# An eight-core fused block of RWKV, two mixtures of experts and attention: the RWKV phase's loads, operands and order of work are rearranged

### What does this kernel compute?

```python
xx = shifted(x) - x
xxx = x + xx * time_maa_x
m = tanh(xxx @ time_maa_w1).reshape(Bc, Tc, 5, 32)
m = einsum('btfe,fec->fbtc', m, time_maa_w2)
xw, xk, xv, xr, xg = (x + xx * (maa[f] + m[f]) for f in range(5))
r, k, v = xr @ W_r, xk @ W_k, xv @ W_v
g = silu(xg @ W_g)
w = time_decay + tanh(xw @ time_decay_w1) @ time_decay_w2
# scan over time, per head: S <- S * exp(-exp(w_t)) + k_t v_t ; y_t = r_t (S_before + u k_t v_t)
y = wkv6(r, k, v, w, u)
yn = group_norm(y) * ln_gamma + ln_beta      # 16 heads of 8 channels
return yn * g @ W_o
```

### What was edited?

- Each transfer of the mixing weights has a semaphore of its own, the weights come as two transfers, and the columns (a 128x10 tile of per-channel constants) are issued first. Each engine waits for what it reads.
- The LoRA products of the second half move behind the spread products of slot 4 of the first front.
- In the first half VectorE adds `xT` to `mixed`, and TensorE makes one product per projection.
- `decay` is written to PSUM (in `ps_s` and `ps_y`) instead of SBUF; the centred sums move to other banks.
- The first scan step stands ahead of the gate; in the second half's scan the centring, the bonus and `ruk` move to other steps, and three filler products of zeros instead of two stand in each of seven steps.
- Of the eight subtractions of the experts' weights two move into the scan steps of the second half, and two into the next phase.
- The four layer norms share one set of semaphores.

```diff
+class Mixing:
+    W_FIRST = 800
...
+    def load(self, sp, aps):
+        w, sel, first = aps["rwkv_weights"], aps["selections"], self.W_FIRST
+        sp.dma_start(self.columns[:], aps["columns"]).then_inc(self.columns_landed, 16)
+        sp.dma_start(self.w[:, 0:first], w[:, 0:first]).then_inc(self.loras_landed, 16)
+        sp.dma_start(self.w[:, first:], w[:, first:]).then_inc(self.weights_landed, 16)
+        sp.dma_start(self.spread[:], sel[:, 64 + 3 * P:64 + 7 * P]).then_inc(self.spread_landed, 16)
+        sp.dma_start(self.sums[:], sel[:, 0:64 + 3 * P]).then_inc(self.sums_landed, 16)
...
-        decay = sb("decay", [P, 2, HT])
...
-        ps_centred, ps_mean = [ps_y, ps_m[0]], [ps_s, ps_m[1]]
-        ps_lora = [ps_p, ps_v]
+        decay = [ps_s[:, 0:HT], ps_y[:, 0:HT]]
+        ps_centred, ps_mean = [ps_p[0], ps_m[0]], [ps_p[1], ps_m[1]]
+        ps_lora = [[ps_p[0][:, 0:HT], ps_p[1][0:32, 0:HT]], [ps_y[:, 0:HT], ps_y[0:32, HT:T]]]
...
 TensorE
             def project(b, f):
...
-                mm(out, w[:, start:start + width], xT[:, cols(b, 1)], start=True, stop=False)
-                pe.wait_ge(mixed_ready, b * 5 + f + 1)
-                mm(out, w[:, start:start + width], mixed[:, b, f, :], start=False, stop=True).then_inc(prod_done, 1)
+                if b:
+                    mm(out, w[:, start:start + width], xT[:, cols(b, 1)], start=True, stop=False)
+                    pe.wait_ge(mixed_ready, b * 5 + f + 1)
+                else:
+                    pe.wait_ge(whole_ready, f + 1)
+                mm(out, w[:, start:start + width], mixed[:, b, f, :], start=(b == 0), stop=True).then_inc(prod_done, 1)
...
             def chunk(b):
                 if b:
                     spread_v(b, 0)
-                    pe.wait_ge(act_free, 2 * BY_ACT)
                 for n in range(SLOTS):
...
                     if b == 0 and n == 6:
+                        sums_wait()
                         sum_ruk(0)
                         sum_four(0, 0)
+                    if b == 0 and n == 7:
+                        pe.wait_ge(mixed_ready, 2 * 5)
+                        keep_busy(nc, ps_m[0], quiet, 2)
+                    if b and n == 0:
+                        pe.wait_ge(state_ready, J)
                     if b and n == 1:
+                        sum_ruk(1)
                         sum_four(0, 1)
                     if b and n == 2:
-                        sum_ruk(1)
                         centre(0)
+                    if b and n == 3:
                         add_bonus(0)
...
                     if b and n < 7:
-                        keep_busy(nc, ps_p[0], quiet, 2)
+                        keep_busy(nc, ps_s, quiet, 3)
...
-            loads.wait(pe)
-            pe.wait_ge(prepared, 1)
-            for b in range(2):
-                loras(b)
+            pe.wait_ge(loads.loras_landed, 16)
+            loras(0)
             for slot in range(FRONT_SLOTS):
+                if slot == 1:
+                    pe.wait_ge(loads.weights_landed, 16)
                 front(0, slot)
                 if slot == 4:
                     spread_v(0, 0)
                     spread_v(0, 1)
+                    loras(1)
...
 GpSimd
             for n in range(J - 1):
                 weigh(1, n)
-            for n in (4, 5, 6):
-                splits.low(pool, n)
+                if n in (1, 3):
+                    splits.low(pool, 4 + n // 2)
             following.on_pool(pool, 0)
-            splits.low(pool, 7)
             following.on_pool(pool, 1)
...
 VectorE
+                    if b == 0:
+                        v.wait_ge(mixed_ready, n + 1)
+                        tt(mixed[:, 0, f, :], mixed[:, 0, f, :], xT[:, cols(0, 1)], ALU.add).then_inc(whole_ready, 1)
...
-                nc.vector.tensor_tensor_scan(state[:, n, cols(b, 1)], decay[:, b, :], kv[:, (b * J + n) % 3, :], before,
+                nc.vector.tensor_tensor_scan(state[:, n, cols(b, 1)], decay[b], kv[:, (b * J + n) % 3, :], before,
...
                 for n in range(J):
-                    if n + 1 < J:
-                        advance(b, n + 1)
-                    scan(b, n)
-                    if n == 1:
-                        weigh_key(b)
+                    if b or n:
+                        if n + 1 < J:
+                            advance(b, n + 1)
+                        scan(b, n)
+                    if b == 0 and n == 1:
+                        weigh_key(0)
                     if b == 0 and n < FRONT_SLOTS:
                         front(1, n)
+                    if b == 0 and n == 7:
+                        weigh_key(1)
...
-            loads.wait(v)
+            v.wait_ge(loads.columns_landed, 16)
...
                 if slot == 5:
                     advance(0, 0)
+                    advance(0, 1)
+                    scan(0, 0)
                 front(0, slot)
...
 the next phase, on GpSimd (late_lows=2)
+            for n in range(experts.PIECES - late_lows, experts.PIECES):
+                experts.low(pool, n)
```

More of the change, by code:

```diff
@@ L123, in wait, with __init__, sb @@
         engine.wait_ge(self.landed, self.full)
+class Mixing:
+    W_FIRST = 800
+    def __init__(self, nc, ctx):
+        def sb(name, shape):
+            return ctx.enter_context(nc.sbuf_tensor(f"mixing_in_{name}", shape, F32))
+        self.w, self.columns = sb("w", [P, 1632]), sb("columns", [P, 10])
+        self.sums, self.spread = sb("sums", [P, 64 + 3 * P]), sb("spread", [P, 4 * P])
+        self.columns_landed, self.loras_landed, self.weights_landed, self.sums_landed, self.spread_landed = (
+            ctx.enter_context(nc.semaphore(f"mixing_{name}_landed"))
+            for name in ("columns", "loras", "weights", "sums", "spread"))
+    def load(self, sp, aps):
[5 more added lines that the diff above has]
+        sp.dma_start(self.sums[:], sel[:, 0:64 + 3 * P]).then_inc(self.sums_landed, 16)
 class Rows:
@@ L144, in load_first @@
 def load_first(sp, aps, rows, mixing):
-    sel = aps["selections"]
     for half in range(2):
@@ L150, in load_first @@
     sp.dma_start(rows.ident[:], aps["ident"]).then_inc(rows.ident_loaded, 16)
-    mixing.load(sp, aps["rwkv_weights"], aps["columns"], sel[:, 0:64 + 3 * P], sel[:, 64 + 3 * P:64 + 7 * P])
+    mixing.load(sp, aps)
 def load_rest(sp, aps, rows, sums, experts, attention):
-    sel = aps["selections"]
     sp.dma_start(rows.codes[:], aps["codes"]).then_inc(rows.rest_loaded, 16)
@@ L160, in load_rest, with __init__ @@
     attention.load(sp, aps["attn_weights"], aps["attn_consts"], aps["attn_columns"])
+class NormSignals:
+    def __init__(self, nc, ctx):
+        self.taken, self.settled, self.variance_ready, self.rstd_ready, self.normed = (
+            ctx.enter_context(nc.semaphore(f"norm_{name}")) for name in ("taken", "settled", "variance_ready", "rstd_ready", "normed"))
 class Norm:
-    def __init__(self, nc, ctx, phase, rows):
+    TAKEN, SETTLED, VARIANCE, RSTD, NORMED = TC, 4, 4, 2, TC
+    def __init__(self, nc, ctx, phase, rows, signals, number):
         def sb(name, shape):
             return ctx.enter_context(nc.sbuf_tensor(f"{phase}_{name}", shape, F32))
-        def sem(name):
-            return ctx.enter_context(nc.semaphore(f"{phase}_{name}"))
+        self.number = number
         self.nc, self.x, self.minus_half = nc, rows.x, rows.minus_half
@@ L183, in __init__, with wait_normed @@
         self.xn = rows.xn
[L185 to L189, removed]
+        self.taken, self.settled, self.variance_ready = signals.taken, signals.settled, signals.variance_ready
+        self.rstd_ready, self.normed = signals.rstd_ready, signals.normed
+    def wait_normed(self, engine, t):
+        engine.wait_ge(self.normed, self.number * self.NORMED + t)
     def wait_statistics(self, engine, t):
-        engine.wait_ge(self.taken, t + 1)
+        engine.wait_ge(self.taken, self.number * self.TAKEN + t + 1)
     def take(self, t, rows):
@@ L201, in join @@
         even, odd = self.stats[:, ts, 0:3], self.stats[:, ts, 3:6]
-        v.wait_ge(self.taken, (half + 1) * HTC)
+        v.wait_ge(self.taken, self.number * self.TAKEN + (half + 1) * HTC)
         self.nc.vector.tensor_tensor(self.sums[:, ts, :], even, odd, ALU.add)
@@ L208, in square_gap @@
         ts = slice(half * HTC, (half + 1) * HTC)
-        v.wait_ge(self.settled, 2 * half + 1)
+        v.wait_ge(self.settled, self.number * self.SETTLED + 2 * half + 1)
         self.nc.vector.scalar_tensor_tensor(self.gap_square[:, ts], self.gap[:, ts], 0.25, self.gap[:, ts], ALU.mult,
@@ L217, in finish @@
         ts = slice(half * HTC, (half + 1) * HTC)
-        v.wait_ge(self.settled, 2 * half + 2)
+        v.wait_ge(self.settled, self.number * self.SETTLED + 2 * half + 2)
         self.nc.vector.tensor_tensor(self.var_eps[:, ts], self.inner[:, ts], self.gap_square[:, ts],
@@ L247, in on_pool @@
         ts = slice(half * HTC, (half + 1) * HTC)
-        pool.wait_ge(self.variance_ready, 2 * half + 1)
```

(65 more changed lines are left out.)

### What did one profiled run look like?

The page is one execution under the profiler, slowest core; times in us unless marked ns, Lnnn a source line. Parts: engine busy times, 40 slices in busy tenths (PEclk is TensorE's granted clock), DMA queues, the critical chain, the costliest instruction groups (busy, mean ns, idle before and its releaser), DMA issues. The chain is left out here.

```text
span 215.6 us, 3246 instructions; the slowest of 8 cores (210.5 to 215.6 us)
## 1 busy us (share of the span) xinstructions
PE 184.1 (85%) x1227; PEld 115.1 (53%) x1227; DVE 141.3 (66%) x307; ACT 104.2 (48%) x164; POOL 69.1 (32%) x77
## 2 busy tenths in 40 slices
PE   7459999879996979879797888888979987979965
PEld 2124755444755768557342355556645454858744
DVE  4232389877984753995477898988761056664991
ACT  2112426732142598901298621657664730689801
POOL 1110046772860557441410000133141302537610
PEclk9967999978999999979999999999999999999999
DMA  4896000000000009300000000000000000008301
GB/s 92 257 341 242 0 3 2 0 0 0 0 3 2 0 5 253 137 3 0 0 0 0 0 3 0 3 0 3 0 3 5 0 0 3 0 3 251 140 0 49
DMA packets 3711, 9.71 MB, mean 45 GB/s; under 512 B 944, under 2 KB 1776, under 8 KB 3440
## 3 DMA queue, kind: packets, MB, share of 16 engines
q1 hardware_dynamic: 3696, 9.52, 14.2%
HBM read 9.22 MB, written 0.29 MB: 44 GB/s over the span
## 5 line engine op out<-in xcount | busy, mean ns | idle before, releaser
L1663 POOL TENSOR_TENSOR moe_hidden_low<-moe_hidden,moe_hidden_high 128x512 fp32r<-128x512 f32 x16 | 26.0, 1626 | 27.7 <-ACT moe_hidden L1630 27.6
L1195 ACT ACTIVATE attn_probs<-attn_ps_b 128x1024 f32<-128x1024 f32 (+1 forms) x24 | 20.8, 882 | 12.0 <-PE attn_ps_b L1009 11.5
L1282 POOL TENSOR_SCALAR_AFFINE_SELECT attn_probs<-attn_probs 128x512 f32<-128x512 f32 x16 | 10.0, 635 | 48.8 <-ACT attn_probs L1195 48.8
L1305 DVE TENSOR_REDUCE attn_maxima<-attn_ps_a 128x2 f32<-128x768 f32 (+6 forms) x23 | 21.3, 943 | 1.8 <-PE attn_ps_a L996 1.5
L1737 DVE TENSOR_TENSOR moe_hidden_low<-moe_hidden,moe_hidden_high 128x512 fp32r<-128x512 f32 x16 | 13.2, 822 | 11.3 <-ACT moe_hidden L1630 11.2
L655 POOL TENSOR_TENSOR rwkv_rs<-rwkv_recept,rwkv_state 128x256 f32<-128x256 f32 x15 | 11.2, 753 | 26.5 <-DVE rwkv_state L733 26.5
L1629 ACT ACTIVATE moe_hidden_high<-moe_ps_h 128x1024 fp32r<-128x1024 f32 x16 | 16.4, 1024 | 6.1 <-PE moe_ps_h L1553 6.1
L1630 ACT ACTIVATE moe_hidden<-moe_ps_h 128x1024 f32<-128x1024 f32 x16 | 16.3, 1020 | 0.0
L1570 PE MATMUL moe_ps_y<-moe_hidden_low,experts_w_high 128*128 128x512 f32 x32 | 10.8, 420 | 4.3 <-DVE moe_hidden_low L1737 4.2
L1548 PE MATMUL moe_ps_h<-moe_x_high,experts_w_high 128*128 128x512 f32 x32 | 13.0, 405 | 1.0 <-DVE moe_x_high L1743 1.0
L1724 DVE TENSOR_TENSOR moe_early_y<-moe_early_y,moe_gate_all 128x512 f32<-128x512 f32 x12 | 11.2, 944 | 3.6 <-DMA moe_gate_all<-moe_gates 3.6
(11 more groups left out here) (299 smaller groups left out, 443.2 us busy)
## 6 DMA issues: line engine op xcount, KB each, us to landing
moe_gate_all<-moe_gates SPq DMA_DIRECT2D x8, 512.0 KB, 7.2
experts_in_w<-in_w SPq DMA_DIRECT2D x2, 1024.0 KB, 11.2
mixing_in_w<-in_rwkv_weights SPq DMA_DIRECT2D x1, 816.0 KB, 6.4
sums_in_centred<-in_centred_sums SPq DMA_DIRECT2D x1, 512.0 KB, 8.3
attention_in_w<-in_attn_weights SPq DMA_DIRECT2D x1, 384.0 KB, 12.0
attention_in_consts<-in_attn_consts SPq DMA_DIRECT2D x1, 320.0 KB, 12.1
x_rows<-in_x SPq DMA_DIRECT2D x2, 128.0 KB, 2.3
mixing_in_spread<-in_selections SPq DMA_DIRECT2D x1, 256.0 KB, 8.5
```

The source lines that it names most:

```text
L1195: fn(probs[:, g % BUFFERS, 2 * pair:2 * pair + 2, at:at + width], banks(("scores", n))[:, :, 0:width], ACT.Exp, scale=SCALE).then_inc(exp_ ...
L1305: last = nc.vector.tensor_reduce(by_row[:, g % 2, t, 2 * pair:2 * pair + 2 * units, MAX_ROW], out[:, :, at:at + (t + 1) * P], AX_X, ALU.max)
L1663: nc.gpsimd.tensor_tensor(hidden_low[:, h, T:], hidden[:, h, T:], hidden_high[:, h, T:].bitcast(F32), ALU.subtract).then_inc(low_ready[1], 1)
```

### What were the times without the change?

| what | value |
|---|---|
| time, median of 3 runs | 220.08 us (218.11 to 232.26) |
| the profiled execution's own time | 217.56 us |
| span of its slowest core (all: 210.5 to 215.6) | 215.6 us |
| busy TensorE, VectorE, ScalarE, GpSimd | 184.1, 141.3, 104.2, 69.1 us |
| first transpose of the next phase on TensorE | 66.09 us |
| first projection input / first scan / last scan of the RWKV phase start at | 17.64 / 28.53 / 55.37 us |

### What did the forecast say?

The prediction took the start of the first phase as bound by loads. Its terms, 5 + 2.5 + 1 + 2 + 3 - 1 - 0.5 = 12 us off about 218.5, gave 206.5 us, range 202 to 211.

### Did it help?

Run time went down by 4.8%.

| | before | after |
|---|---|---|
| median of all runs | 220.61 us (218.11 to 232.26, 4 runs) | 213.38 us (209.29 to 217.75, 4 runs) |
| the profiled execution's own time | 217.56 us | 209.34 us |
| span of its slowest core (all cores) | 215.6 us (210.5 to 215.6) | 207.6 us (203.4 to 207.6) |
| first transpose of the next phase, slowest core | 66.09 us | 56.59 us |

The ratio is 0.9524, 95% interval [0.9367, 0.9682]: faster. The other two runs after took 209.34 and 209.29 us.

A forecast was written before the change was run, and what follows sets the result against it.

The forecast's parts named there:

- the wait: Start of the first phase: VectorE's 5.08 us idle until the last of four transfers lands would go, 5 us off.
- the half clock: TensorE's LoRA products, 13.39 to 17.64 us at clock 0.50: only the first half's, at full clock, 2.5 us less.
- the single product: First half's projections: one product each saves TensorE five products, each waits for an extra addition; 1 us gained.
- the scans: Scans stretched from 0.68 to 1.63 us beside GpSimd: decay in PSUM and two subtractions leaving the phase save 2 us.
- the dealt centring: Second half: VectorE's 3.11 us wait for a spread product behind TensorE's centring goes when dealt over the steps, 3 us.
- The second half's LoRA products behind the first front: Second half's LoRA products return later, before the last projection: 1 us back; leaving the start was within 2.5 us less.
- the late subtractions: Weight subtractions moved later, together with the extra filler products: a cost of 0.5 us.
- All that the phase gains comes off the whole: First of four phases, 66 of 215.6 us: nothing later overlaps it, so its earlier end shortens the whole.
- The way in which the time would not have fallen: Additions' gaps drop TensorE to half clock through both halves, giving back 12 us: 219 us; chance 0.04 within 2%.

### Why was the prediction right, and where its steps were not?

The forecast was 206.5 us, 202 to 211, faster; the kernel took 209.3 us (ratio 0.9524). The direction and the first cause hold. The saving, put at 12 us, was 8.2 us between the profiled executions and 10.5 by the mean of the runs before. (The base of 218.5 lies below the mean, 219.1, of the two runs named for it.) In the sum of 12 us the wait was sized right, the half clock too small, and the single product, the scans and the dealt centring too large. That the total came so near is partly luck: these errors partly cancel.

**Main cause.** Before, each engine waited for all transfers of the mixing weights, and TensorE, five microseconds without a product, went on at half clock (0.50 from 12.07 to 17.64 us). With only the waits split and the transfers reordered, and scans, projections and centring as before, the old kernel is at 0.9599 of its time; with only the common wait put back, the new one is at 0.995. The early start is most of the gain: by the median of the eight cores the next phase starts at 65.1 us before, at 57.4 with the waits split alone, and at 56.5 with the whole change.

**The wait, put at 5 us.** VectorE's idle time before its first subtraction fell from 5.08 to 0.86 us. The wait by itself, put back in the changed kernel with TensorE kept working through it by filler products, moves the next phase by 4.9 us (61.4 against 56.5; 4.2 by the cores whose clock never fell). This term was right.

**The half clock, put inside a term of 2.5 us for the LoRA products.** This term was mis-sized: it counted the clock only until the first mixing product. With the wait put back in the changed kernel the clock costs another 4.0 us (next phase at 65.4 without fillers, at 61.4 with them), as it stayed at 0.50 until 32 us on the slowest core; in the old kernel fillers through the wait give 2.9 us in the same measure, and 1% of the time.

The Trainium skill, in "TensorE: Matmul & The Clock Gate" (section "HAM oscillation — how this bites in real kernels"), describes this chain, a wait for a transfer that drops TensorE to its lower clock for the products behind it; the trace of the changed kernel with the wait put back agrees, with 0.52 granted from 12.07 to 17.64 us, around the end of 5.26 us of idle time, and 0.50 behind it.

**The second half's LoRA products behind the first front, 2.5 us off (with the half clock) and 1 us back.** Apart from the clock the move brought little. With the waits split and both halves' products in front, the second half's first mixed input comes at 21.9 us (median of the cores); with the whole change at 21.1. So all that the change does up to there besides the waits is worth 0.8 us. The first scan starts 2.5 us earlier (18.8 against 21.3), but the gate (the silu of the last projection), ahead of which it was moved, comes no earlier (20.7 against 20.6). The move was not run by itself.

**One product instead of two per projection in the first half, 1 us.** Nothing that shows: with two products put back the kernel took 209.5 to 209.7 us against 209.3.

**Scans that stretch, 2 us.** The mechanism was right, its place on the path was wrong. After the change no scan of the first half takes over 683 ns on the slowest core, and with the decay back in SBUF they take up to 1345, yet the next phase then starts 0.2 us later, and the way to it from the second half's first mixed input takes 35.9 us instead of 35.5. The busy times of the first half's scan steps, from the second half's first mixed input to the last scan, show why; slowest core before the change, then after it (stretch, length, TensorE, weight loads, VectorE, ScalarE, GpSimd, clock):

```profile
29.14:41.84 12.70, 12.15 (x54) 6.73 (x52) 11.47 (x23) 7.49 (x16) 8.47 (x10) 1.00 0.01 2
```

```profile
21.11:33.81 12.70, 12.11 (x53) 6.96 (x54) 9.69 (x23) 7.03 (x15) 7.62 (x9) 1.00 0.02 7
```

Both take 12.70 us, TensorE is busy in 12.1 of them, and VectorE's 1.8 us of saved work turned into waiting, most of it for spread products (2.5 us in this stretch, 0.5 before).

The Trainium skill, in "SBUF — State Buffer" (section "SBUF: two separate sides"), says that a VectorE operation with two SBUF inputs and a GpSimd operation that reads SBUF exclude each other from a shared pair of ports; the trace agrees: 1.63 us with the decay in SBUF beside a subtraction, 0.68 with it in PSUM.

**The 3.11 us wait of VectorE for a spread product in the second half's scan, to be dealt away for 3 us.** Half of it was the clock, which the forecast did not see. Before the change six of the eight cores, the slowest among them, fell to half clock a second time, in the second half's scan, and waited 2.9 to 3.6 us there; the two that stayed at 1.00 waited 1.5 us, as do cores at full clock with the waits split alone. From the second half's first mixed input to the next phase these two cores took 35.3 us and the slowest one 37.0; after the change it takes 35.4 to 35.5 on every core. So at full clock the scans, the dealt centring and the third filler together gained nothing there, and VectorE now waits five times for spread products, 3.1 us in all. The slowest core's 1.5 us in that part are the second fall that is gone. No core of the kernel after falls there, and none with the wait put back; with the waits split alone, and the old centring, one of eight did. Whether the dealt work or the third filler keeps the clock up was not tried, nor were the late subtractions, put at 0.5 us with the extra filler.

**All that the phase gains comes off the whole.** Not quite: of the slowest core's 9.5 us, 1.5 go back in the expert phases, where the clock falls to 0.70 and 0.75 in two stretches.

**The way in which the time would not have fallen**, additions that leave gaps and drop TensorE to half clock, occurred on a small scale. Six cores stay at 1.00 up to 55 us. Two fall shortly after 18 us, behind the stretch with the additions (core 1: TensorE busy in 6.1 of the 8.0 us from 10 to 18, then a clock of 0.61 from 18 to 22), and start the next phase 1.0 to 1.6 us later than the median of the six. With two products and no additions no core fell there, but other cores with nearly the same gaps stayed at 1.00, so the cause is not shown. And with the common wait put back, the changed kernel's slowest core stayed at 0.50 from 17.64 to 28.50 us, with TensorE shown busy in 10.37 of 10.86, where the old kernel's slowest core had 0.94 over the same stretch; whether the additions' gaps do that was not isolated.

### What carries over to other kernels?

Let each engine wait for what it reads, and issue the small transfer that the first operation needs ahead of the large ones: one shared semaphore cost 4 to 5 us of waiting and 3 to 5 us of half clock behind it (the split and the order were tried together). If a wait can't be avoided, filler products through it keep the clock up, here for 1% of the time. Before an operation is made shorter, look at which engine is busy throughout its stage: here TensorE was, so faster scans became waits. Before a wait is priced, look at the clock of its stretch: half of the 3.11 us was the clock, and a core of the same run at full clock showed it.

### What did the runs show that was not expected?

- The half clock can outlast its cause by far: 5.26 us of idle time were followed by 0.50 until 32 us on one core of the changed kernel with the wait put back, while two other cores of the same run reached the first scan 4 us earlier (24.9 against 28.9).
- A core's end goes with its share of such falls. Cores at a mean clock of 1.000 ended at 203.4 to 204.8 us after the change, those at 0.984 to 0.991 at 206.6 to 207.6; in the profiled execution before, no core was above 0.983, and that one ended at 210.5, the others at 213.0 to 215.6.
- An operation with both inputs in SBUF is stretched by GpSimd operations beside it (up to 1791 ns for a scan of 745), and one input in PSUM is enough to end that (742 to 746 ns for all eight).
